# Latent attention: fewer, fuller first-pass tiles, a new order of places, and denominators summed over key tiles by GpSimd

## The chip, the cores and the metric

The kernel runs on the 8 cores of one Trainium2 chip. Each core has a TensorE (PE, with its weight loads as PEld), a VectorE (DVE), a ScalarE (ACT), a GpSimd (POOL), and a SyncE (SP) whose queue issues the transfers. Two cores take one row of the batch of four: both carry the whole row through the stages up to the gated attention, and behind it each keeps half of the token tiles. The metric is device time in microseconds (us) of the slowest core.

## The reference

A chain of residual blocks over x of shape (4, 512, 128): linear attention, a mixture of experts, latent attention, the experts again, then gated attention, a quantized linear layer, capped attention and the linear layer again. The part that the change touches is the third block, latent attention with 16 heads, here cut to its core:

```python
q  = concat(nq @ w_dq_nope, rope(nq @ w_dq_rope))          # 96 wide a head
k1 = concat(ckv @ w_dk_nope, rope(x @ w_krope) / 16)       # latent keys
ks, vs = 32 selected tokens (top_k of x @ w_imp)           # selected keys
kw, vw = x @ w_wink (roped), x @ w_winv                    # window keys
a1 = attn(q, k1, v1, causal=True)
a2 = attn(q, ks, vs, causal=False)
a3 = attn(q, kw, vw, causal=True)
out = (g0 * a1 + g1 * a2 + g2 * a3) @ w_proj               # attn = softmax(q k / sqrt(96)) v
```

## The kernel before, in words

The whole kernel is one launch with one block of instructions per stage. The stage in question is `mla_heads`. Every engine gets its instructions in a fixed order and waits on semaphores.

Heads go in groups of four (`g` = 0 to 3); a group and one kind of keys is a quad, and the eight quads alternate LATENT, WINDOW. In a quad the four heads sit side by side: for the scores each head has 32 of PE's 128 rows (four row tiles at once, banks 0 to 3, one bank a head), for the values each head has 32 of its columns (bank 4 the numerators, bank 5 the denominators). Keys are four tiles of 128; causality leaves a key tile `kt` 512, 384, 256 or 128 queries (`WIDTH`). A quad's scores are made in three units, key tile 0, key tiles 1 and 3, key tile 2; each unit has three parts of 32 rows in float32 (parts 0 to 2) and a fourth that subtracts each query's maximum (part 3, from AUG).

That maximum is the first pass: before a quad's scores, q times k is computed in bf16 once per head and query tile, with the causal mask added by a second matmul (lines L1549 and L1551), and DVE reduces the bank to one number a query (L1805, into NM). The 16 maxima of quad n+1 are spread over quad n, in its gaps. `turn` (L1556) transposes NM, ACT copies it to AUG.

All such side work goes through a ring of two banks, 6 and 7, in one order, `ITEMS`: an item may be put into its bank only when the item two places before it has been read out (`wait_taken`), by DVE or by ACT. Side work is: `q`, `win`, `latent` (the projections of the next group), `ks` (selected keys, L1529 on PE, then six operations on DVE, L1770 to L1785), `pick_scores`, `turn_picked` and `picked` (attention to the selected tokens, L1564, L1569, L1573), `turn`, and the maxima. `gaps_of(n)` lists what stands in each of a quad's nine gaps; `MAXES_IN_GAP` says how many maxima.

ACT takes exponentials of each unit (L1719) and copies the numerators out. POOL zeroes the masked part of each diagonal tile (`cut`, L1882), ropes q and window keys (L1875, L1876), multiplies numerators with inverse denominators (`norm`) and adds the selected part (`join`, L1900). DVE inverts the denominators (`invert`, from L1819) and turns them back (`turn_back`, to L1832). PE's values, numerators and denominators alike, are L1610: the denominators are the same matmul with a stationary block of ones. SP's queue moves q and window keys from the staging tiles (Kp in the names) into QB and KWB, and latent keys into K1B, head by head; a maximum waits for its own head's transfers.

In the rows `big` with L1719 or L1882 is the tile of unit 2's probabilities, `probs` that of units 0 and 1.

Of the kernel before, what the change touches and what calls it, by code (L numbers as in the profile page):

```python
# [31 lines left out]
P = 128  # L32
# [3 lines left out]
NG = 4  # L36
# [1112 lines left out]
FIRST_TILES = [3, 2, 1, 0]  # L1149
GAPS = 9  # L1150
MAXES_IN_GAP = {LATENT: [0, 1, 2, 2, 3, 2, 1, 3, 2], WINDOW: [0, 1, 2, 2, 2, 2, 2, 2, 3]}


def maxima(n):

    return [("max", n, j, i) for j in range(4) for i in FIRST_TILES] if n < len(QUADS) else []


def gaps_of(n):

    g, x = QUADS[n]
    gaps = [[] for _ in range(GAPS)]
    gaps[0].append(("turn", n))
    if g + 1 < NG and x == LATENT:
        for gap, item in ((1, ("q", g + 1, 0)), (2, ("q", g + 1, 1)), (3, ("q", g + 1, 2)), (1, ("latent", g + 1))):
            gaps[gap].append(item)
    elif g + 1 < NG:
        for gap, item in ((1, ("win", g + 1, 0)), (2, ("win", g + 1, 1)), (3, ("win", g + 1, 2)), (7, ("ks", g + 1))):
            gaps[gap].append(item)
    if n == 0:  # L1170
        for gap, item in ((1, ("window_values", 2)), (5, ("vs",)), (6, ("window_values", 3))):
            gaps[gap].append(item)
    if x == LATENT:
        gaps[5].append(("pick_scores", g))
    else:
        gaps[6].append(("turn_picked", g))
        gaps[8].append(("picked", g))
    rest = maxima(n + 1)
    for gap, count in zip(gaps, MAXES_IN_GAP[x]):
        now, rest = rest[:count], rest[count:]  # L1180
        gap[:] = now + gap if ("pick_scores", g) in gap else now[:1] + gap + now[1:]
    return gaps
# [232 lines left out]
def mla_heads(nc, m, mw):  # L1415
# [3 lines left out]
    with ExitStack() as ctx:  # L1419
        s, used = sems(nc, ctx, "mla", "weights_even weights_odd filled vector_took scalar_took plain nope roped cast "  # L1420
                       "moved_q0 moved_q1 moved_q2 moved_q3 moved_win0 moved_win1 moved_win2 moved_win3 "
                       "moved_latent0 moved_latent1 moved_latent2 moved_latent3 scores probs cut read picked_max picked_exp "
# [45 lines left out]
        def last_max(n):  # L1468
            return ("max", n, 3, FIRST_TILES[-1])
# [3 lines left out]
        with nc.Block() as block:  # L1473
# [34 lines left out]
            def _(pe):  # L1508
# [5 lines left out]
                def put(item):  # L1514
# [25 lines left out]
                    elif kind == "max":  # L1540
                        _, n, j, i = item
                        g, x = QUADS[n]
                        if i == FIRST_TILES[0]:
# [5 lines left out]
                        pe.matmul(bank[:, 0:(i + 1) * P], first_q(g)[:, j, i * P:(i + 1) * P], first_k(n)[:, j, 0:(i + 1) * P],  # L1549
# [67 lines left out]
                for item in OPENING:  # L1617
                    put(item)
# [48 lines left out]
            def _(act):  # L1667
# [67 lines left out]
                for n, (g, x) in enumerate(QUADS):  # L1735
# [7 lines left out]
                    if g + 1 < NG:  # L1743
                        cast(n + 2)
# [992 lines left out]
```

## Time and profile before

| what | value |
|---|---|
| median of 3 runs | 687.78 us (687.68 to 688.25) |
| the profiled execution, its own time | 693.67 us |
| its span, slowest core (5) | 691.7 us |
| spans of the eight cores | 674.6 to 691.7 us |
| PE busy | 566.9 us, 82% of the span |
| DVE, ACT, POOL busy | 373.5, 285.6, 103.6 us |

A profile is of one execution and of its slowest core. Busy time of PE holds modelled ends, so what PE really lacks is read from the starts of its instructions and from its waits. Releasers are inferred from semaphores. The stage lies at about 194 to 432 us of core 5.

### The profile page before, as it was taken

Reading aid. Unit: us, or ns where it says so; the run is one execution under the profiler, and the core shown is the slowest. Engines: PE = TensorE matmul, PEld = TensorE weight load, DVE = VectorE, ACT = ScalarE, POOL = GpSimd, SP = SyncE. Lnnn points to the kernel's source line nnn. Section 1 sums busy time; section 2 is a strip of 40 time slices with the busy share of each in tenths; the row PEclk is TensorE's granted clock in tenths of the full one; section 3 lists DMA queues with packets and bytes.
Section 4 is the critical chain, followed back from the end, with each engine's and each line's share of the span. In section 5 each row is a group of like instructions: output and inputs, shape, how many; then the busy total and the mean of one; then the engine's idle time right before and its main releaser. Section 6 shows DMA issues by size and latency. Waiting matters only on the chain. (4 is left out here: it accounts for less than half of the span.)

```text
span 691.7 us, 11872 instructions; the slowest of 8 cores (674.6 to 691.7 us)
## 1 busy us (share of the span) xinstructions
PE 566.9 (82%) x4529; PEld 339.2 (49%) x4529; DVE 373.5 (54%) x971; ACT 285.6 (41%) x542; POOL 103.6 (15%) x113
## 2 busy tenths in 40 slices
PE   6878688897788998998999898558879775799973
PEld 3766354554442433444444355434545444566753
DVE  3667667353755445455446441767733367533346
ACT  2314777552631333423424322277756342254421
POOL 2024001100411222312223311400110000000000
PEclk9996999998797998999999999899999976688885
DMA  9300000002002002000000000000000001100000
GB/s 261 119 1 1 0 2 1 1 1 76 0 20 72 24 9 62 9 23 24 10 24 20 6 1 1 1 0 3 1 1 1 0 1 61 50 2 1 1 0 8
DMA packets 7513, 15.61 MB, mean 23 GB/s; under 512 B 1953, under 2 KB 6433, under 8 KB 7202
## 3 DMA queue, kind: packets, MB, share of 16 engines
q1 hardware_dynamic: 7458, 14.86, 7.1%
q8 instruction: 36, 0.59, 0.4%
q14 instruction: 19, 0.16, 0.1%
HBM read 11.05 MB, written 0.13 MB: 16 GB/s over the span
## 5 line engine op out<-in xcount | busy, mean ns | idle before, releaser
L1805 DVE TENSOR_REDUCE NM<-bank 128x1 bf16<-128x512 f32 (+3 forms) x128 | 60.4, 491 | 83.1 <-PE bank L1551 82.0
L911 DVE TENSOR_REDUCE Qp<-bank 128x1 bf16<-128x128 f32 (+3 forms) x128 | 55.2, 484 | 27.2 <-PE bank L488 26.6
L811 ACT ACTIVATE big<-bank 128x512 f32<-128x512 f32 (+1 forms) x96 | 47.5, 530 | 7.2 <-PE bank L497 6.4
L486 PE MATMUL bank<-Q,QB 128*128 128x128 bf16 (+3 forms) x128 | 34.8, 319 | 7.0 <-DVE Qp L911 5.3
L1719 ACT ACTIVATE probs<-bank 128x1024 f32<-128x1024 f32 x32 | 31.1, 1025 | 21.7 <-PE bank L1593 21.7
L495 PE MATMUL bank<-QB,Q 128*128 128x512 bf16 (+3 forms) x128 | 31.6, 299 | 7.3 <-ACT big L811 7.2
L452 PE MATMUL bank<-X,tables_sb 128*128 128x128 f32 x180 | 25.2, 302 | 4.7 <-PEq L628 1.8
L1551 PE MATMUL bank<-maskqkb,identb 128*128 128x128 bf16 x128 | 28.9, 229 | 0.0
L446 ACT ACT_TABLE_LOAD x17 | 21.8, 1283 | 16.6 <-PEq L161 9.7
L1882 POOL TENSOR_SCALAR_AFFINE_SELECT probs<-probs 128x512 f32<-128x512 f32 x24 | 16.1, 685 | 78.9 <-ACT probs L1719 78.9
L2348 PE MATMUL bank<-probs,PT 128*64 128x128 f32 (+1 forms) x128 | 27.1, 373 | 0.9 <-ACT Q L2397 0.6
L488 PE MATMUL bank<-maskqkb,identb 128*128 128x128 bf16 x128 | 27.7, 229 | 0.0
L1048 ACT ACTIVATE big<-bank 128x512 f32<-128x512 f32 x30 | 16.9, 596 | 26.0 <-PE bank L998 26.0
L452 PEld LDWEIGHTS bank<-X,tables_sb 128*128 128x128 f32 x180 | 23.9, 214 | 6.2 <-issue 5.7
L2351 PE MATMUL bank<-probs,big 128*64 128x128 f32 (+1 forms) x128 | 26.9, 374 | 0.0
L1593 PE MATMUL bank<-Q 32*128 32x512 f32 (+3 forms) x256 | 26.0, 523 | 0.6 <-ACT probs L1719 0.5
L426 POOL COPY A<-g16b 128x512 f32<-128x512 f32 x9 | 5.5, 610 | 139.4 <-DVE g16b L420 139.4
L1549 PE MATMUL bank<-K1B,QB 96*128 96x512 bf16 (+1 forms) x64 | 20.2, 331 | 7.0 <-DVE NM L1805 4.0
L497 PE MATMUL bank<-maskkqb,identb 128*128 128x128 bf16 x128 | 24.5, 219 | 0.0
L495 PEld LDWEIGHTS bank<-QB,Q 128*128 128x128 bf16 x128 | 12.4, 97 | 23.7 <-issue 14.3
L2348 PEld LDWEIGHTS bank<-probs,PT 128*64 128x64 f32 x128 | 18.1, 156 | 9.9 <-issue 5.6
L1593 PE MATMUL bank<-Q,Qp 32*128 32x512 f32 (+3 forms) x256 | 21.8, 452 | 0.8 <-ACT probs L1719 0.8
(436 smaller groups left out, 1315.7 us busy)
## 6 DMA issues: line engine op xcount, KB each, us to landing
weights_sb<-weights SPq DMA_DIRECT2D x1, 4942.0 KB, 22.2
big<-s_weights SPq DMA_DIRECT2D x1, 1856.0 KB, 8.6
QB<-Kp SPq DMA_DIRECT2D x48, 32.0 KB, 1.9
KWB<-Kp SPq DMA_DIRECT2D x48, 32.0 KB, 1.9
big<-m_weights SPq DMA_DIRECT2D x1, 1280.0 KB, 6.5
big<-m_weights SPq DMA_DIRECT2D x2, 640.0 KB, 4.1
tables_sb<-tables SPq DMA_DIRECT2D x1, 665.0 KB, 8.0
K1B<-Kp SPq DMA_DIRECT2D x16, 32.0 KB, 1.9
```

The costliest lines, as they stand in the source:

```text
L452: pe.matmul(bank[:, 0:P], m.ident, m.X[:, 0, :], start=True, stop=True)
L486: pe.matmul(bank[:, 0:(i + 1) * P], q[:, i * P:(i + 1) * P], k[:, 0:(i + 1) * P], start=True, stop=False, skip_group_check=True)
L488: pe.matmul(bank[:, i * P:(i + 1) * P], m.identb[:], m.mask_qk[:], start=False, stop=True, skip_group_check=True).then_inc(done, 1)
L495: pe.matmul(bank[:, at:at + WIDTH[kt]], k[:, kt * P:(kt + 1) * P], q[:, kt * P:SEQ], start=(n == 0), stop=False, skip_group_check=True)
L811: act.activation(probs[:, n % 6, UNIT_AT[u]:UNIT_AT[u] + unit_cols(u)], m.ps[2 + (3 * n + u) % 2][:, 0:unit_cols(u)], ACT.Exp, scale=scale ...
L911: dve.tensor_reduce(q_parts[:, 8 * (n // 2) + 2 * i + n % 2, MAX_COL:MAX_COL + 1], max_bank(m, 4 * n + i)[:, 0:(i + 1) * P], AX.X, ALU.max ...
L1551: mm = pe.matmul(bank[:, i * P:(i + 1) * P], m.identb[:], m.mask_qk[:], start=False, stop=True, skip_group_check=True)
L1593: mm = pe.matmul(m.ps[j][:, at:at + WIDTH[kt]], keys, queries, start=(part == 0 and at_piece == 0), stop=(part == 3), skip_group_check=True)
L1719: act.activation(m.probs[u][:, j:j + 2, 0:cols], X[:, j:j + 2, 0:cols], ACT.Exp, scale=scale).then_inc(s["probs"], 1)
L1805: done = dve.tensor_reduce(m.NM[:, i, 32 * j:32 * j + 1], bank[:, 0:(i + 1) * P], AX.X, ALU.max, negate=True)
L2348: pe.matmul(m.ps[4][r, cols], b.v[g % 2][:, kt, r], p, start=(kt == 0), stop=(kt == NT - 1), skip_group_check=True)
L2351: mm = pe.matmul(m.ps[5][r, cols], m.pick8[:, (8 - g) % 8:(8 - g) % 8 + 64], p, start=(kt == 0 and g == 0), stop=(kt == NT - 1 and g == PA ...
```

## The change

Three things change in `mla_heads`, and one allocation.

1. The first pass. The four 512-wide and the four 384-wide maxima stay one head each. The 256-wide ones are made for two heads in one bank, and the 128-wide ones for four heads in one bank, with one mask matmul for all heads of a bank. A quad has 11 ring items of this kind and not 16, over the same columns. The order is by query tile, widest first, and no longer by head.
2. The places. Eight gaps take the place of nine, and the lists are written out. Unit 0's parts 0 and 1 stand together, unit 2's four parts stand together, `turn` shares gap 0 with a projection, `turn_picked` moves from gap 6 to gap 3 and `picked` from 8 to 5. ACT casts the next window keys before unit 1's exponentials, DVE inverts after gap 2 and turns back after gap 3.
3. The denominators. In quads 0 to 6 POOL adds, in float32, the probabilities of key tiles 1, 3 and 2 over key tile 0's for queries 128 to 511 into a new tile `den_sum`, three additions a quad behind its cuts. PE takes the denominators from it with one 384-wide piece (`denominators`), and from key tile 0 directly for queries 0 to 127 (`first_denominators`). The last quad keeps the old way.
4. `den_sum` takes 8 KB of each partition; `dynamic_dma_scratch_size` is set to 4096.

```diff
+FIRST_PASS = [(3, (j,)) for j in range(4)] + [(2, (j,)) for j in range(4)] + [(1, (0, 1)), (1, (2, 3)), (0, (0, 1, 2, 3))]
...
+        plan = [[("turn", n), ("q", g + 1, 0)], [MAX, ("q", g + 1, 1)], [MAX, ("latent", g + 1)], [MAX, ("q", g + 1, 2)],
+                [MAX, MAX], [("pick_scores", g), MAX], [MAX, MAX], [MAX, MAX, MAX]]
...
+                        for at, j in enumerate(heads):
+                            pe.matmul(tiles[:, at, :], first_q(g)[:, j, i * P:(i + 1) * P], first_k(n)[:, j, 0:cols],
+                                      start=(at == 0), stop=False, skip_group_check=True)
+                        mm = pe.matmul(tiles[:, :, i * P:cols], m.identb[:],
+                                       m.mask_qk[:].unsqueeze(1).to_broadcast([P, len(heads), P]), start=False, stop=True,
                                        skip_group_check=True)
...
+                def denominators(n):
+
+                    pe.wait_ge(s["summed"], 3 * n + 3)
+                    for j in range(4):
+                        mm = pe.matmul(m.ps[5][32 * j:32 * j + 32, P:SEQ], m.ones[:, 0:32], m.den_sum[:, j, P:SEQ],
+                                       start=True, stop=True, skip_group_check=True)
+                    mm.then_inc(s["read"], 1)
...
-                    scores(n, 0, [0])
+                    scores(n, 0, [0, 1])
                     fill(0)
-                    scores(n, 0, [1, 2])
+                    scores(n, 0, [2])
                     fill(1)
                     scores(n, 0, [3])
                     if n:
-                        values(n - 1, 1, [3], [4, 5], True)
-                        values(n - 1, 2, [2], [4, 5], True)
+                        values(n - 1, 1, [3], True)
+                        values(n - 1, 2, [2], False)
+                        denominators(n - 1)
...
                     if n:
                         act.wait_ge(s["read"], 3 * (n - 1) + u + 1)
+                        act.wait_ge(s["summed"], 3 * (n - 1) + u + 1)
...
+                def add(n, u):
+                    pool.wait_ge(s["cut"], cuts_count(n, u))
+                    for kt, at in UNITS[u]:
+                        if kt == 0:
+                            continue
+                        to = m.den_sum[:, :, kt * P:SEQ]
+                        before = m.probs[0][:, :, P:SEQ] if kt == 1 else to
+                        if kt == 1:
+                            if n:
+                                pool.wait_ge(s["read"], 3 * n)
+                        else:
+                            pool.wait_ge(s["summed"], 3 * n + (1, 0, 2, 1)[kt])
+                        pool.tensor_tensor(to, before, m.probs[u][:, :, at:at + WIDTH[kt]], ALU.add).then_inc(s["summed"], 1)
...
                     cut(n, 1)
+                    if n != LAST:
+                        add(n, 1)
                     if x == WINDOW:
                         join(g)
                     cut(n, 2)
+                    if n != LAST:
+                        add(n, 2)
```

On PE, the end of the window quad of group 1, before: `ks` (L1529) stands between maxima, and `picked` (L1573) after two more of them.

```order
L1593 MATMUL bank<-AUG1,onesb 128x256 x4
L1610 MATMUL bank<-probs,PT 32x384 x4
L1610 MATMUL bank<-probs,ones 32x384 x4
L1549 MATMUL bank<-K1B,QB 128x128
L1551 MATMUL bank<-maskqkb,identb 128x128
L1529 MATMUL bank<-probs,big 128x32 x3
L1549 MATMUL bank<-K1B,QB 128x512
L1551 MATMUL bank<-maskqkb,identb 128x128
L1549 MATMUL bank<-K1B,QB 128x384
L1551 MATMUL bank<-maskqkb,identb 128x128
L1573 MATMUL bank<-Y,big 128x512
```

The same place of the changed kernel (its lines L1546 and L1548 are the maxima, L1591 the scores, L1608 the values, L1522 `ks`):

```order
L1591 MATMUL bank<-AUG1,onesb 128x256 x4
L1522 MATMUL bank<-probs,big 128x32 x3
L1546 MATMUL bank<-K1B,QB 128x384
L1548 MATMUL bank<-maskqkb,identb 128x128
L1546 MATMUL bank<-K1B,QB 128x256 x2
L1548 MATMUL bank<-maskqkb,identb 128x2x128
L1608 MATMUL bank<-probs,PT 32x384 x4
L1546 MATMUL bank<-K1B,QB 128x256 x2
L1548 MATMUL bank<-maskqkb,identb 128x2x128
L1546 MATMUL bank<-K1B,QB 128x128 x4
L1548 MATMUL bank<-maskqkb,identb 128x512
```

`ks` now follows unit 2's scores directly, `picked` has gone ahead of them, the denominators of this place are gone, and the narrow tiles of several heads share a bank.

On POOL, the window quad of group 1 before, from the cut of unit 0 on:

```order
L1882 AFFINE_SELECT probs<-probs 128x4x128
L1875 TENSOR_TENSOR K1<-K1,big 128x512
L1876 TENSOR_TENSOR K1<-K1,big 128x512
L1891 TENSOR_TENSOR Aall<-A,R 128x512
L1882 AFFINE_SELECT probs<-probs 128x4x128 x2
L1900 TENSOR_TENSOR Aall<-Aall,big 128x512
L1882 AFFINE_SELECT big<-big 128x4x128
```

And of the changed kernel (L1901 is the cut, L1916 the addition, L1933 the join):

```order
L1901 AFFINE_SELECT probs<-probs 128x4x128
L1894 TENSOR_TENSOR K1<-K1,big 128x512
L1895 TENSOR_TENSOR K1<-K1,big 128x512
L1924 TENSOR_TENSOR Aall<-A,R 128x512
L1901 AFFINE_SELECT probs<-probs 128x4x128 x2
L1916 TENSOR_TENSOR den_sum<-probs 128x4x384
L1916 TENSOR_TENSOR den_sum<-den_sum,probs 128x4x128
L1933 TENSOR_TENSOR Aall<-Aall,big 128x512
L1901 AFFINE_SELECT big<-big 128x4x128
L1916 TENSOR_TENSOR den_sum<-den_sum,big 128x4x256
```

Two additions stand between the cuts of unit 1 and the join, and the third behind the cut of unit 2.

## Rows read from the trace of the kernel before

**Rows 1.** The cores view: span and granted clock, slowest and fastest core.

```profile
core 5: 691.7 us, clock 0.894
...
core 6: 674.6 us, clock 0.919
```

**Rows 2.** Page, part 1: busy us of each engine (share of the span).

```profile
PE 566.9 (82%) x4529; PEld 339.2 (49%) x4529; DVE 373.5 (54%) x971; ACT 285.6 (41%) x542; POOL 103.6 (15%) x113
```

**Rows 3.** Windows from 195 to 432 us, the whole stage: their sum.

```profile
sum 237.00, PE 213.04 PEld 101.41 DVE 113.89 ACT 78.41 POOL 58.34; mean PE 23.67 PEld 11.27 DVE 12.65 ACT 8.71 POOL 6.48
```

**Rows 4.** Waits of PE, 216 to 425 us: us in total, times, longest.

```profile
PE bank L1549 <- DVE NM L1805: 5.1, 14, 0.5
PE bank L1573 <- DVE NM L1805: 3.8, 3, 1.4
PE bank L1610 <- POOL big L1882: 2.1, 1, 2.1
```

**Rows 5.** Windows at three ends of window quads; the clock follows the counts.

```profile
270.00:279.00 9.00, 7.27 (x32) 2.77 (x36) 2.64 (x7) 1.17 (x2) 1.85 (x2) 0.62 0.30 89
...
326.00:335.00 9.00, 7.56 (x38) 2.75 (x38) 2.71 (x6) 1.17 (x2) 1.85 (x2) 0.81 0.04 9
...
372.00:381.00 9.00, 7.50 (x78) 3.59 (x76) 4.90 (x14) 2.93 (x5) 2.45 (x3) 1.00 0.16 41
```

**Rows 6.** Timeline of PE, pieces of values L1610: start us, us, instruction.

```profile
299.49 0.85 PE L1610 MATMUL bank<-probs,B 128*32 128x384 f32 x8
300.15 0.83 PE L1610 MATMUL bank<-probs,ones 128*32 128x384 f32 x8
```

**Rows 7.** Timeline of PE, end of a latent quad.

```profile
300.98 0.22 PE L1551 MATMUL bank<-maskqkb,identb 128*128 128x128 bf16 x1
301.04 0.38 PE L1549 MATMUL bank<-KWB,QB 96*128 96x512 bf16 x1
...
302.80 0.22 PE L1551 MATMUL bank<-maskqkb,identb 128*128 128x128 bf16 x1
302.95 1.14 PE L1593 MATMUL bank<-Q,Qp 32*128 32x512 f32 x8
```

**Rows 8.** Timeline of PE in a window quad: the ring's longest wait.

```profile
326.93 1.12 PE L1573 MATMUL bank<-Y,big 128*128 128x512 f32 x2 [1.20 <-DVE NM L1805]
```

**Rows 9.** Lines by form of DVE: the widest and the narrowest maximum.

```profile
L1805 DVE TENSOR_REDUCE NM<-bank 128x1 bf16<-128x512 f32 x32 | 22.2, 693 | 40.3 <-PE bank L1551 40.3
...
L1805 DVE TENSOR_REDUCE NM<-bank 128x1 bf16<-128x128 f32 x32 | 9.4, 294 | 25.5 <-PE bank L1551 25.2
```

**Rows 10.** Timelines: POOL over a latent quad, ACT at unit 1's exponentials.

```profile
294.06 1.22 POOL L1882 TENSOR_SCALAR_AFFINE_SELECT probs<-probs 128x512 f32<-128x512 f32 x2
300.75 0.63 POOL L1882 TENSOR_SCALAR_AFFINE_SELECT big<-big 128x512 f32<-128x512 f32 x1 [5.47 <-ACT big L1719]
310.03 1.04 POOL L1882 TENSOR_SCALAR_AFFINE_SELECT probs<-probs 128x512 f32<-128x512 f32 x1 [8.64 <-ACT probs L1719]
...
316.14 1.94 ACT L1719 ACTIVATE probs<-bank 128x1024 f32<-128x1024 f32 x2 [0.50 <-PE bank L1593]
```

**Rows 11.** Timelines of DVE and POOL: one operation alone, and beside POOL.

```profile
177.52 0.35 DVE L1350 SCALAR_TENSOR_TENSOR R<-big,own,tables_sb 128x128 f32<-128x128 f32 x1
...
181.74 1.25 DVE L1350 SCALAR_TENSOR_TENSOR R<-big,own,tables_sb 128x128 f32<-128x128 f32 x1
...
181.59 1.26 POOL L1404 TENSOR_TENSOR Q<-Q,tables_sb 128x512 f32<-128x512 f32 x1
```

**Rows 12.** Timeline of DVE: selected keys in a window quad.

```profile
325.39 0.19 DVE L1777 TENSOR_TENSOR KS<-KS,KS_sin 128x32 f32<-128x32 f32 x1
...
325.72 0.56 DVE L1785 TENSOR_TENSOR probs<-KS,tables_sb 128x384 f32<-128x384 f32 x1
```

**Rows 13.** Timelines of SyncE's queue (SPq) and DVE in the opening.

```profile
202.63 7.31 SPq L1487 DMA_DIRECT2D QB<-Kp  x12
...
214.76 1.94 DVE L1805 TENSOR_REDUCE NM<-bank 128x1 bf16<-128x512 f32 x4 [0.59 <-PE bank L1551]
```

More of the change, by code:

```diff
@@ L1148 @@
 QUADS = [(g, x) for g in range(NG) for x in (LATENT, WINDOW)]
-FIRST_TILES = [3, 2, 1, 0]
-GAPS = 9
-MAXES_IN_GAP = {LATENT: [0, 1, 2, 2, 3, 2, 1, 3, 2], WINDOW: [0, 1, 2, 2, 2, 2, 2, 2, 3]}
+LAST = len(QUADS) - 1
+GAPS = 8
+FIRST_PASS = [(3, (j,)) for j in range(4)] + [(2, (j,)) for j in range(4)] + [(1, (0, 1)), (1, (2, 3)), (0, (0, 1, 2, 3))]
+MAX = ("max",)
 def maxima(n):
-    return [("max", n, j, i) for j in range(4) for i in FIRST_TILES] if n < len(QUADS) else []
+    return [("max", n, i, heads) for i, heads in FIRST_PASS] if n < len(QUADS) else []
@@ L1173, in gaps_of @@
[L1173 to L1182, printed above, removed]
+    if x == LATENT:
+        plan = [[("turn", n), ("q", g + 1, 0)], [MAX, ("q", g + 1, 1)], [MAX, ("latent", g + 1)], [MAX, ("q", g + 1, 2)],
+                [MAX, MAX], [("pick_scores", g), MAX], [MAX, MAX], [MAX, MAX, MAX]]
+    else:
+        plan = [[("turn", n), ("win", g + 1, 0)], [("win", g + 1, 1), MAX], [MAX, ("win", g + 1, 2)], [MAX, ("turn_picked", g)],
+                [MAX, MAX], [MAX, ("picked", g), MAX], [("ks", g + 1), MAX, MAX], [MAX, MAX]]
@@ L1185 @@
+    if n == 0:
+        for gap, item in ((3, ("window_values", 2)), (4, ("window_values", 3)), (6, ("vs",))):
+            plan[gap].append(item)
+    rest = iter(maxima(n + 1))
+    gaps = [[next(rest, None) if item == MAX else item for item in gap] for gap in plan]
+    new = ("q", "win", "latent", "ks")
+    return [[item for item in gap if item and not (item[0] in new and item[1] == NG)] for gap in gaps]
 OPENING = [("q", 0, 0), ("q", 0, 1), ("q", 0, 2), ("latent", 0), ("pick",), ("ks", 0), ("window_values", 0),
@@ L1421, in mla_heads @@
                        "moved_q0 moved_q1 moved_q2 moved_q3 moved_win0 moved_win1 moved_win2 moved_win3 "
-                       "moved_latent0 moved_latent1 moved_latent2 moved_latent3 scores probs cut read picked_max picked_exp "
+                       "moved_latent0 moved_latent1 moved_latent2 moved_latent3 scores probs cut read summed picked_max picked_exp "
                        "picked_sum picked_rden picked_scaled ks_parts ks_ready num_out den_out rden rden_wide spread "
@@ L1596, in scores, with values @@
                         mm.then_inc(s["scores"], 1)
-                def values(n, u, tiles, banks, last):
+                def values(n, u, tiles, last):
                     g, x = QUADS[n]
@@ L1607, in values @@
                         at = dict(UNITS[u])[kt]
-                        for bank in banks:
+                        for bank in (4, 5) if n == LAST else (4,):
                             for j in range(4):
@@ L1615, in values, with first_denominators @@
                         mm.then_inc(s["read"], 1)
+                def denominators(n):
[4 more added lines that the diff above has]
+                    mm.then_inc(s["read"], 1)
+                def first_denominators(n):
+                    for j in range(4):
+                        mm = pe.matmul(m.ps[5][32 * j:32 * j + 32, 0:P], m.ones[:, 0:32], m.probs[0][:, j, 0:P],
+                                       start=True, stop=True, skip_group_check=True)
+                    mm.then_inc(s["read"], 1)
                 for item in OPENING:
@@ L1803, in take @@
                     else:
[L1804 to L1806 removed]
+                        _, _, i, heads = item
+                        tiles = bank[:, 0:(i + 1) * P * len(heads)].rearrange("p (j c) -> p j c", j=len(heads))
+                        to = m.NM[:, i, :].rearrange("p (j r) -> p j r", r=32)[:, heads[0]:heads[-1] + 1, 0]
+                        done = dve.tensor_reduce(to, tiles, AX.X, ALU.max, negate=True)
                     done.then_inc(taken(item), 1)
```

62 lines of the change are left out of this document (27 added, 35 removed).

## The prediction, made before the changed kernel was run

> **What bounds the kernel now.** The cores first: the slowest has 691.7 us at a mean clock of 0.894, the fastest 674.6 at 0.919 [rows 1]. They do the same work here, so the time is that of the core that the clock treats worst, and a saving counts if all cores have it. Then the page: PE is busy 82% of the span, POOL 103.6 us of it [rows 2]. The change lies in one stage, so I read that: in 237 us of it PE is busy 213, DVE 114, ACT 78, POOL 58 [rows 3]. PE sets the pace; the reader is to look for what PE does and for what it waits. The waits of PE between 216 and 425 us have eleven rows, which add to 18.6 us; three are shown [rows 4]. Of these 3.4 are at the stage's end, where PE waits for the last cut (the 2.1 shown) and for exponentials. The other 15.2 are waits on the ring, nearly all for a maximum that DVE has yet to take. Last, the clock: after two of three window quads' ends it falls to 1.2 GHz for some us, mean 0.62 over 9 us at 270 and 0.81 at 326, but it stays at 2.4 GHz over the same place at 372 [rows 5].
>
> **Denominators.** Two 384-wide pieces, numerators and then denominators, start 0.66 us after each other [rows 6]. That is 1.7 ns a column, so 0.22 for 128, 0.44 for 256 and 0.88 for 512. A quad's denominators were 512 + 384 + 256 + 128 = 1,280 columns, 2.2 us; now they are 384 + 128 = 512 columns, 0.88. The removed 768 are 0.66 + 0.44 + 0.22 = 1.32 us, in seven quads 9.2 us. All of it is on PE's own path, as PE is never ahead by more than the waits above. Bounds: 9.2 at the most; less by what turns into a wait.
>
> **Order of pieces.** From a mask matmul to the next whole-array matmul it is 0.06 us, from a mask matmul to a piece in row tiles 0.15 [rows 7]: a change of tiling costs about 0.09. Counted in the two orders, a quad had 19 such changes and has 17. In eight quads that is 16 x 0.09 = 1.4 us. The five maxima fewer save no columns, since the wide mask streams the same ones; what they save is hand-overs.
>
> **Ring waits.** A 512-wide maximum takes DVE 0.69 us, a 128-wide one 0.29 [rows 9]; 128 columns more cost 0.13, so a 384-wide one 0.56. Four heads' narrow tiles in one bank take 0.69 and not 4 x 0.29. DVE's work per quad falls from 7.9 to 7.1 us, which is off the path; on the path is the run of maxima with nothing between. Before, a latent quad ended in five in a row; now it ends in three, and a window quad in two. Waits that I still find in the new order: at a latent quad's end the third maximum needs the first one's bank, whose 0.69 on DVE starts 0.2 after PE's last column, while PE has 0.4 of the second to do: 0.5, and 0.3 in small ones. In a window quad `ks` and a 384-wide maximum hold DVE some 1.9 (1.4 from its first operation to the end of L1785 at 326.3, 0.56), while PE has a maximum and 0.7 of values to do and starts late: 0.3, and 0.3 again at the last place. The longest wait of before, 1.20 us of `picked` behind two maxima and `ks` [rows 8], goes: `picked` now has scores around it. Left are 4 x 0.8 + 3 x 0.6 = 5.0, and some 0.7 that I may have missed: gain 15.2 - 5.7 = 9.5. Bounds: at least 4 (the three long waits at `picked`, 3.8 by rows 4), at most 13.
>
> **What POOL takes on.** The trace has no 4 x 384 addition. A 512-element one with two inputs from SBUF takes 1.26 us [rows 11]; the additions have 1,536, 512 and 1,024 elements, so by proportion 3.8 + 1.3 + 2.5 = 7.6 us a quad, 53 us in all. Is it hidden? In a latent quad POOL's cuts of unit 1 end at 294.06 + 1.22 = 295.28. The first two additions end 5.1 later, at 300.4, and the cut of unit 2 stood at 300.75 anyway. Then 0.63 and 2.5: `den_sum` is ready at 303.9. The next quad's first cut is at 310.03 [rows 10]; PE's `denominators` come some 3 us ahead of it, as exponentials of 1.94 us [rows 10] and their start lie between. Slack 3 us, 2 when the quad is shorter. In a window quad the join adds 1.3, but `picked` has moved ahead of unit 2's scores, and I find the same slack of 2 to 3 us. Behind the additions on POOL's queue are the cut of unit 2 (PE reads it a quad later), the next cut of unit 0, and rope, which the cast waits for; each has over 2 us. ACT's new wait on `summed` is for sums made a quad earlier: nothing. Transfers: a maximum now needs head 3's transfers three places after head 0's, but in the steady state they land over 5 us earlier. So this is costed at nothing; the cover is POOL's idle time, and without it PE would wait up to 7.6 us a quad.
>
> The Trainium skill, GPSIMD Engine Reference, section Engine selection, says not to give two-input elementwise work to GpSimd, which is about twice as slow at it as VectorE. It speaks against the change; by its measured figure of 4,497 ns for 2,048 elements the three additions would be estimated at 6.7 us a quad, within the same slack.
>
> **What the additions do to DVE.** Here I see a loss. The same DVE operation with two SBUF inputs, 128 wide, takes 0.35 us alone and 1.25 while POOL's addition of 1.26 runs; it ended as that one ended (182.99 against 182.85) [rows 11]. DVE's maxima read PSUM and are free of this. But L1777 and L1785 of `ks` read SBUF twice [rows 12], and in before POOL was idle there. In the new order `ks` follows unit 2's scores directly, some 3 us after the cuts of unit 1, just when the 3.8 us addition runs. I put L1777 0.8 us late, and L1785, behind the second addition, 1.2 more: 2.0 us, in which DVE takes no maximum. The ring is at its tightest there, so PE waits them too: 3 window quads x 2.0 = 6.0 us. Bounds 0 and 3 x 3.8 = 11.4.
>
> The Trainium skill, SBUF, section SBUF: two separate sides, calls the pair of ports that these two engines share an exclusive lock, held for the whole instruction; by that rule the delay is as in the sum, and the trace's 1.25 agrees.
>
> **The opening.** 16 maxima become 11, but the first four now need heads 0 to 3 at once. The twelve transfers of q are issued from 202.63 to 209.94 and the last lands some 1.9 later, near 211.5. From there four 0.69, four 0.55 and four 0.69 less overlap end at about 216.5; DVE's last maxima of before ended at 216.7 [rows 13]. Taken as nothing, bounds -1.5 and +0.5.
>
> **The clock.** The fall at 270 cost 0.38 x 9 = 3.4 us, that at 326 0.19 x 9 = 1.7 [rows 5]. They stand behind the wait at `picked`. If no wait of that size is left, they go: 5.1 us. With 2.0 us of waiting at `ks` I expect them to stay, and take nothing.
>
> **The sum.** 9.2 + 1.4 + 9.5 - 6.0 = 14.1 us. The profiled execution took 693.67 us by its own clock, 2.0 above its span; 14.1 less is 679.6. The median of the runs is 5.9 below the profiled one; from 687.8 it is 673.7 us.
>
> **The rivals.**
> *A. `ks` meets no addition, or the wait is absorbed.* The time of `ks` is worked out to 1 us only, and the addition lasts 3.8. Then 9.2 + 1.4 + 9.5 and the clock's 5.1: 25.2 less, 662.6 us. For it speaks that the wait of before, and with it the clock's fall, surely moves; against it that POOL is busy there for 5 of 7 us.
> *B. The gain in waits is small.* New waits take the place of the old ones, at projections, which are two DVE operations as wide as the widest maximum, 1.4 us, with one maximum between, and behind the cast before unit 1's exponentials. With the lower bound of 4 the sum is 9.2 + 1.4 + 4 - 6 = 8.6, with two more collisions (DVE's COPY and `scale_picked`) some 6: 679 to 682 us.
> *C. Slower: POOL falls behind.* Its place is PE's wait before `denominators`, with all of PE's queue behind it. The slack is 2.5 us and the gain of the sum 14.1 / 7 = 2.0 a quad, so this decides once the additions take 7.6 + 4.5 = 12.1 us a quad, 3.9 ns an element against 2.5 in the row (1.26 us for 512). At 13 us PE waits 2.9 a quad, the kernel is 7 x 0.9 = 6 us slower: 694. For it speaks that the trace has no addition over four strided rows; against it, no two-input operation of POOL in it strays from 1.3 us.
> *D. No change.* Only if PE were not the bound of the stage; 90% busy speaks against.
>
> **How the numbers follow.** The forecast, with 668 to 678 as its own range, 0.50. A 0.22, B 0.20, C 0.05, D 0.03. The clock in later stages shifts with time and may move the slowest core by 2 to 3 us either way. The range 662 to 681 holds the first, most of A and most of B. A measurement of this kernel tells 0.2%, 1.4 us, from no change: faster 0.92, within 0.2% 0.03, slower 0.05.
>
> **What the profile would show.** Denominators: 7 pieces of 384 and 7 of 128 from ones, none of 256 except in the last quad. Additions of 3.8, 1.3, 2.5 us, and no wait of PE for POOL except at the end. `ks` operations of over 1 us, followed by waits of PE on DVE of 1 to 2 us in three window quads: right for the forecast; at 0.2 us, rival A. Clock at 2.4 GHz from 225 us on: A. The prediction is wrong if PE waits before the `den_sum` piece, or if the ring's waits stay at 15.

## The result, and the profile after

The changed kernel takes 659.24 us (median of four runs, 658.0 to 659.66) against 687.78: a ratio of 0.958, with a 95% interval of 0.956 to 0.960. Some executions of any of these kernels run slower as a whole, at a lower granted clock on the cores of one die, and the medians here and below leave them out. The forecast was 673.7 us with a range of 662 to 681, so it is wrong: the sign is right, and the gain, 28.5 us, is twice the 14.1 of the sum. The profiled execution took 658.0 us, its slowest core 656.3. The slowest and the fastest core:

```profile
core 2: 656.3 us, clock 0.912
...
core 7: 650.5 us, clock 0.922
```

The cores are closer together than before, and the slowest has a mean clock of 0.912 and not 0.894 [rows 1]. Most of that is not the change's doing. In the profile of before, cores 4 and 5 spend 260 us behind the stage and the other six 246 to 248; over 600 to 640 us core 5 has a granted clock of 0.81 and core 3 of 0.98:

```profile
600.00:640.00 40.00, 38.72 (x257) 26.67 (x258) 14.94 (x33) 18.74 (x37) 0.00 (x0) 0.81 0.01 1
```

```profile
600.00:640.00 40.00, 38.82 (x313) 28.55 (x312) 18.07 (x41) 20.53 (x41) 0.00 (x0) 0.98 0.00 1
```

So core 5, from which the prediction's rows were read, is slowest by what happens in the last stage. In `mla_heads` it is one of the faster ones, 238.0 us against a median of 240.4.

Part 1 of the page of the changed kernel:

```profile
PE 539.2 (82%) x4377; PEld 329.6 (50%) x4377; DVE 373.9 (57%) x931; ACT 285.2 (43%) x542; POOL 153.8 (23%) x134
```

Against [rows 2] PE has 28 us less, POOL 50 us more, and the others are as they were. This is what the text of the change leads one to expect. Now the waits of PE between 216 and 404 us, the same part of the stage as in [rows 4] (us in total, times, longest):

```profile
PE bank L1546 <- DVE NM L1824: 7.1, 8, 1.7
PE bank L1546 <- DVE KS L1791: 1.0, 3, 0.3
PE bank L1591 <- ACT probs L1734: 0.8, 2, 0.6
PE bank L1518 <- DVE big L1782: 0.7, 1, 0.7
PE bank L1532 <- DVE NM L1824: 0.6, 1, 0.6
PE bank L1529 <- DVE NM L1824: 0.4, 1, 0.4
```

They add to 10.6 us where those of before added to 18.6. The waits at `pick_scores`, `picked` and the last cut are gone. What is left lies mainly in one place. The timeline of PE at the end of the window quad of group 1 (start us, us, instruction, [idle before, released by]):

```profile
313.43 0.86 PE L1522 MATMUL bank<-probs,big 128*128 128x32 f32 x6
...
314.83 0.39 PE L1546 MATMUL bank<-K1B,QB 96*128 96x256 bf16 x2 [0.32 <-DVE KS L1791]
...
315.26 0.85 PE L1608 MATMUL bank<-probs,PT 128*32 128x384 f32 x8
317.80 0.39 PE L1546 MATMUL bank<-K1B,QB 96*128 96x256 bf16 x2 [1.69 <-DVE NM L1824]
```

PE waits 1.69 us for a maximum, behind `ks` (L1522). The same stretch on DVE, and on POOL:

```profile
314.88 0.69 DVE L1794 TENSOR_TENSOR KS<-KS,KS_sin 128x32 f32<-128x32 f32 x1
...
315.71 1.57 DVE L1802 TENSOR_TENSOR probs<-KS,tables_sb 128x384 f32<-128x384 f32 x1
```

```profile
312.08 3.43 POOL L1916 TENSOR_TENSOR den_sum<-probs 128x1536 f32<-128x1536 f32 x1
315.60 1.26 POOL L1916 TENSOR_TENSOR den_sum<-den_sum,probs 128x512 f32<-128x512 f32 x1
316.82 1.58 POOL L1933 TENSOR_TENSOR Aall<-Aall,big 128x512 f32<-128x512 f32 x1
```

L1794 took 0.69 instead of 0.19 us and ended at 315.57, as the addition ended at 315.51; L1802 took 1.57 instead of 0.56 [rows 12], 0.42 past the end of the next addition at 316.86. POOL paid as well: the join took 1.58 where 1.27 is usual. This is the collision that the prediction priced at 2.0 us a window quad: the two operations are late by 0.50 and 1.01 us, 1.5 together, and PE waits 1.69. The clock follows it. Windows behind the three places (us, busy of PE, PEld, DVE, ACT, POOL, then the granted clock):

```profile
270.00:279.00 9.00, 8.84 (x51) 3.07 (x54) 4.33 (x8) 0.60 (x2) 3.59 (x3) 0.81 0.20 71
318.00:327.00 9.00, 8.90 (x58) 3.10 (x60) 4.34 (x8) 0.86 (x2) 3.32 (x3) 0.81 0.02 5
366.00:375.00 9.00, 8.67 (x74) 3.31 (x77) 2.88 (x6) 3.00 (x4) 3.56 (x4) 0.81 0.01 2
```

Three falls of 0.19 x 9 = 1.7 us each, where before had 3.4, 1.7 and none on this view's core [rows 5] (3.4, 3.4 and none in the median of the cores).

POOL's additions by form, over the stage, and the two that bound the slack in a latent quad, with PE's piece that needs them:

```profile
L1916 POOL TENSOR_TENSOR den_sum<-probs 128x1536 f32<-128x1536 f32 x7 | 24.0, 3433 | 0.6
L1916 POOL TENSOR_TENSOR den_sum<-den_sum,big 128x1024 f32<-128x1024 f32 x7 | 16.4, 2346 | 0.6
...
L1916 POOL TENSOR_TENSOR den_sum<-den_sum,probs 128x512 f32<-128x512 f32 x7 | 8.9, 1268 | 0.5
```

```profile
343.00 2.34 POOL L1916 TENSOR_TENSOR den_sum<-den_sum,big 128x1024 f32<-128x1024 f32 x1
```

```profile
350.15 0.83 PE L1619 MATMUL bank<-den_sum,ones 128*32 128x384 f32 x8
```

3.43 + 1.27 + 2.35 = 7.05 us a quad (7.6 were predicted). In this quad the sums are ready at 345.34, 4.8 us before PE's piece starts. PE never waits for POOL in this window. The last quad of the stage, the end of it in before and in the changed kernel:

```profile
424.73 1.01 PE L1610 MATMUL bank<-big,PT 128*32 128x256 f32 x8 [2.10 <-POOL big L1882]
```

```profile
403.78 0.64 PE L1608 MATMUL bank<-big,PT 128*32 128x256 f32 x8
```

The 2.10 us for the last cut are gone. Nothing in the prediction's sum stands for that.

### The profile page after: what moved, and what is told of

The parts are those of the page before. It is cut to its first block and busy times, and to the rows that moved or that the text cites. A ratio compares the mean times of both kernels' runs of the same rounds, so it can differ in the third digit from the quotient of the medians.

```text
span 656.3 us, 11556 instructions; the slowest of 8 cores (650.5 to 656.3 us)
## 1 busy us (share of the span) xinstructions
PE 539.2 (82%) x4377; PEld 329.6 (50%) x4377; DVE 373.9 (57%) x931; ACT 285.2 (43%) x542; POOL 153.8 (23%) x134
## 5 line engine op out<-in xcount | busy, mean ns | idle before, releaser
L1824 DVE TENSOR_REDUCE NM<-bank 128x1 bf16<-128x512 f32 (+3 forms) x88 | 54.7, 642 | 33.5 <-PE bank L1548 32.8
L1901 POOL TENSOR_SCALAR_AFFINE_SELECT probs<-probs 128x512 f32<-128x512 f32 x24 | 14.8, 634 | 71.7 <-ACT probs L1734 71.7
L452 PE MATMUL bank<-X,tables_sb 128*128 128x128 f32 x180 | 26.8, 315 | 4.7 <-PEq L628 1.8
L452 PEld LDWEIGHTS bank<-X,tables_sb 128*128 128x128 f32 x180 | 25.7, 227 | 6.5 <-issue 6.2
L488 PE MATMUL bank<-maskqkb,identb 128*128 128x128 bf16 x128 | 27.8, 229 | 0.0
L1699 ACT CAST AUG<-bank 128x512 bf16<-128x512 f32 x8 | 4.7, 585 | 53.2 <-PE bank L1554 53.2
L1591 PE MATMUL bank<-Q 32*128 32x512 f32 (+3 forms) x256 | 27.3, 559 | 0.2 <-ACT probs L1734 0.2
L1546 PE MATMUL bank<-K1B,QB 96*128 96x512 bf16 (+3 forms) x64 | 17.3, 332 | 10.4 <-DVE NM L1824 8.4
L495 PEld LDWEIGHTS bank<-QB,Q 128*128 128x128 bf16 x128 | 12.6, 99 | 23.8 <-issue 14.7
L1916 POOL TENSOR_TENSOR den_sum<-probs 128x1536 f32<-128x1536 f32 x7 | 24.0, 3433 | 0.6
L2385 PE MATMUL bank<-probs,PT 128*64 128x128 f32 (+1 forms) x128 | 22.6, 329 | 1.2 <-DVE probs L2487 0.6
L1548 PE MATMUL bank<-maskqkb,identb 128*128 128x128 bf16 (+2 forms) x88 | 22.6, 256 | 0.0
L2388 PE MATMUL bank<-probs,big 128*64 128x128 f32 (+1 forms) x128 | 22.4, 329 | 0.0
```

The costliest lines, as they stand in the source:

```text
L452: pe.matmul(bank[:, 0:P], m.ident, m.X[:, 0, :], start=True, stop=True)
L488: pe.matmul(bank[:, i * P:(i + 1) * P], m.identb[:], m.mask_qk[:], start=False, stop=True, skip_group_check=True).then_inc(done, 1)
L495: pe.matmul(bank[:, at:at + WIDTH[kt]], k[:, kt * P:(kt + 1) * P], q[:, kt * P:SEQ], start=(n == 0), stop=False, skip_group_check=True)
L1548: mm = pe.matmul(tiles[:, :, i * P:cols], m.identb[:], m.mask_qk[:].unsqueeze(1).to_broadcast([P, len(heads), P]), start=False, stop=True, ...
L1591: mm = pe.matmul(m.ps[j][:, at:at + WIDTH[kt]], keys, queries, start=(part == 0 and at_piece == 0), stop=(part == 3), skip_group_check=True)
L1824: done = dve.tensor_reduce(to, tiles, AX.X, ALU.max, negate=True)
```

## How the experiments are read

The change touches one stage, and the clock of the others differs from core to core and from execution to execution. So each kernel is compared by its stage `mla_heads`: from the first to the last matmul of it on each core, and the median over the eight cores. It is divided at the first exponentials of each quad. The time in front of it is 193 to 196 us in all kernels and the time behind it 246 to 250 us on most cores. "Clock" is the sum of (1 - granted clock) over the stage, what the throttle took. All values are us, worked out from the profiled execution of each kernel, and good to about 0.1. Quads are counted from 0, so window quad 3 is the one of group 1.

| kernel | opening | window quad 3 | latent quad 4 | window quad 5 | last quad | stage | clock |
|---|---|---|---|---|---|---|---|
| before | 32.9 | 30.3 | 25.0 | 25.1 | 22.1 | 240.4 | 14.1 |
| e7, the new first pass alone | 32.0 | 25.2 | 23.1 | 22.7 | 22.1 | 219.3 | 5.7 |
| e2, GpSimd's sums alone | 32.6 | 29.6 | 23.8 | 27.4 | 22.0 | 233.3 | 14.0 |
| e4, all but sharing | 32.9 | 29.1 | 24.0 | 25.7 | 18.0 | 229.0 | 17.8 |
| e1, all but GpSimd's sums | 30.9 | 22.7 | 24.2 | 20.7 | 18.0 | 211.3 | 4.4 |
| after | 30.4 | 24.7 | 22.9 | 22.9 | 18.0 | 211.9 | 9.2 |
| e6, an addition doubled | 30.7 | 27.9 | 22.9 | 26.0 | 21.4 | 224.0 | 15.8 |
| e10, `picked` late | 30.7 | 26.9 | 22.9 | 23.8 | 22.1 | 220.4 | 12.7 |
| e8, e1 with `ks` early | 30.6 | 21.3 | 25.1 | 19.3 | 18.0 | 209.7 | 4.2 |
| e3, after with `ks` early | 30.7 | 20.0 | 23.8 | 18.1 | 18.0 | 201.2 | 4.2 |
| e11, e3 and the opening by head | 29.7 | 20.0 | 23.8 | 18.1 | 18.0 | 200.2 | 4.2 |

## The experiments

When the first four (e1 to e4) ran, the kernel before spread from 688.8 to 740.7 us. So of their totals only the profiled ones are given, and what is said of them rests on the stage.

**e1, denominators back on TensorE, all else as changed.**

```diff
-                        for bank in (4, 5) if n == LAST else (4,):
+                        for bank in (4, 5):
...
-                    if n != LAST:
-                        add(n, 1)
```

> The changed kernel with one part undone: the denominators are made by PE from all four key tiles again, GpSimd adds nothing, and the order and the shared banks stay. Theory: PE gets 768 columns a quad back, 7 x 1.32 = 9.2 us, but the operations of ks on VectorE no longer wait for an addition, so PE's waits of 0.3 + 1.7 us in three window quads go (6 us) and with them the three falls of the clock behind them (some 2 us each): 9.2 - 6 - 6 = about 3 us faster than the changed kernel, 655 to 660 us; the ks operations take 0.2, 0.2 and 0.56 us. Rival: the waits at ks come from the order and not from GpSimd; then they stay and the kernel takes 668 us.

Profiled 659.1 us, inside the 655 to 660 of the theory, but not the 3 us faster that it was built on: the stage is 211.3, the same as with GpSimd's sums. PE's waits behind `ks` and the three falls of the clock go, as the theory has it. The operations of `ks` take 0.49, 0.18 and 0.56 us and not 0.2, 0.2 and 0.56, since in its new place the first of them meets a cut of POOL (0.63 us): a smaller collision that needs no addition. In the changed kernel the third part of the change gains nothing net: a latent quad takes 1.3 us more without it (24.2 against 22.9), a window quad 2.1 less (22.7 against 24.7).

**e2, GpSimd's sums alone, in the old order.**

```diff
-                        values(n - 1, 2, [2], [4, 5], True)
+                        values(n - 1, 2, [2], [4], False)
+                        denominators(n - 1)
...
+                    if n != LAST:
+                        add(n, 1)
```

> The kernel before with the third part of the change alone: GpSimd adds the probabilities, PE takes the denominators from den_sum, order and first pass are the old ones. Theory: 9.2 us fewer on PE; the first addition ends before ks is asked for in the old order, so ks costs little more, but the join and the cut of unit 2 come behind the additions; 677 to 680 us against 688. Rival: the waits in the old order grow by what PE saves, no more than 3 us faster, 685 us.

Profiled 680.0 us, the upper end of what the theory gave. The ratio is 0.985 with an interval of 0.968 to 1.001, which does not tell it from no change; the stage is 7.1 us shorter. Latent quad 4 gains 1.3 us. Window quad 5 loses 2.3, but it lost no clock in before and loses 3.4 us here; without the clock it gains 1.1.

**e3, `ks` in gap 0 of the window quad.**

```diff
-        plan = [[("turn", n), ("win", g + 1, 0)], [("win", g + 1, 1), MAX], [MAX, ("win", g + 1, 2)], [MAX, ("turn_picked", g)],
-                [MAX, MAX], [MAX, ("picked", g), MAX], [("ks", g + 1), MAX, MAX], [MAX, MAX]]
+        plan = [[("turn", n), ("ks", g + 1), ("win", g + 1, 0)], [("win", g + 1, 1), MAX], [MAX, ("win", g + 1, 2)], [MAX, ("turn_picked", g)],
+                [MAX, MAX], [MAX, ("picked", g), MAX], [MAX, MAX], [MAX, MAX]]
```

> The changed kernel with ks moved from gap 6 to gap 0 of each window quad, between turn and the first window projection, where GpSimd has ended its additions and has no cut yet. Theory (the pair of ports held by the long addition is what delays ks): its operations take 0.2, 0.2 and 0.56 us, PE's waits of 1.7 us after the values of unit 1 go in three quads, and the clock no longer falls at their ends: 3 x (1.7 + 0.3 + 2) = 12 us less, minus some 2 us of small waits at the new place: 649 us. Rival: the waits come from the run of maxima at the quad's end and stay; 657 to 659 us.

The total, 657.7 us, is that of the rival, and the stage, 201.2, is that of the theory: 10.7 us shorter. DVE's tile view of it shows the last operation of `ks` back at its undisturbed time (min, median and max ns):

```profile
L1802 DVE TENSOR_TENSOR probs<-KS,tables_sb x2: 557/558/560, 250.2 to 294.0; 128x384 f32<-128x384 f32 x2
```

Where the 10.7 us went in the total is seen far behind the change, in the last stage. The same window of core 2 in this execution and in a later one of the same kernel (e12):

```profile
560.00:600.00 40.00, 38.73 (x254) 28.41 (x255) 16.41 (x45) 16.22 (x32) 0.00 (x0) 0.79 0.00 1
```

```profile
560.00:600.00 40.00, 37.90 (x279) 28.51 (x278) 18.96 (x51) 18.18 (x37) 0.28 (x2) 0.91 0.00 1
```

The granted clock is 0.79 in one and 0.91 in the other. Six of the eight cores had this in e3, at a cost of some 10 us (258 us behind the stage, 248 on the other two cores). It is no property of this kernel: the profile of before has it on cores 4 and 5 (260 us), that of e4 on the same two (258). e12 decides what the total is without it.

**e4, the new places and GpSimd's sums, but no sharing** (16 maxima, the shared ones replaced by single ones in the same place).

```diff
+FIRST_PASS = [(i, (j,)) for i in (3, 2, 1, 0) for j in range(4)]
+SHARES = [1] * 8 + [2, 2, 4]
```

> The changed kernel with its first pass split again into 16 items, one head a bank, in the same places (the shared items become runs of 2, 2 and 4). Theory: the runs at the quads' ends are bound by hand-overs; eight narrow maxima take VectorE 4 x 0.42 + 4 x 0.29 = 2.85 us where three wide ones take 2.1, and PE waits for each second one: 0.8 to 1 us in each of seven quads, 665 to 666 us. Rival: ks and its delay set the end of a window quad and the latent quads' ends are hidden: within 2 us of the changed kernel, 661.

Profiled 682.7 us, stage 229.0: far over both values. The order of the tiles, widest first, and the places stay here; only the sharing goes. Without it 17.1 us of the 28.5 are lost, 8.6 of them clock. This was the first sign that the mis-sized term is the sharing.

**e7, the new first pass alone**, in the nine old gaps and with the denominators on TensorE.

```diff
-FIRST_TILES = [3, 2, 1, 0]
-MAXES_IN_GAP = {LATENT: [0, 1, 2, 2, 3, 2, 1, 3, 2], WINDOW: [0, 1, 2, 2, 2, 2, 2, 2, 3]}
+MAXES_IN_GAP = {LATENT: [0, 1, 1, 1, 2, 1, 1, 2, 2], WINDOW: [0, 1, 1, 1, 2, 1, 2, 1, 2]}
```

> The kernel before, with its nine gaps, its places and its denominators on TensorE, but with the first pass of the change: eleven maxima a quad, shared banks, widest tiles first. All numbers are the median over the cores of the length of the stage mla_heads: 240.4 us before, 211.9 after, 229.0 in the new places without sharing. Theory S, sharing is worth its 17 us in either order of places: stage 222 to 226, opening near 30.4 (from 32.9), the stage's tail still 22.1 because picked stays last; total 670 to 674 us. Rival P, it needs the new places, since hand-overs pile up wherever maxima follow each other: stage 234 or more, total 681 or more.

668.4 us (ratio 0.973, 0.969 to 0.977), stage 219.3: the theory's direction, and 3 us past its range. The new first pass is worth 21.1 us by itself. The edit holds two things, the shared banks and the order by tile and not by head; no run has the new order without sharing in the old gaps, so how the 21.1 divide is not shown. That sharing is most of it is suggested by e4, where it alone is worth 17.1. All of PE's waits between 216 and 410 us:

```profile
PE bank L1553 <- DVE NM L1812: 4.2, 14, 0.5
PE bank L1615 <- POOL big L1888: 2.1, 1, 2.1
PE bank L1598 <- ACT probs L1724: 1.7, 4, 0.7
PE bank L1539 <- DVE big L1770: 0.4, 1, 0.4
PE bank L1615 <- DVE big L1825: 0.2, 1, 0.2
```

8.6 us against 18.6, `picked` and `pick_scores` no longer among them though they stand in their old gaps; the 2.1 for the last cut stays. 10 us less waiting and 8.4 us less clock make 18.4 of the 21.1.

**e8, e1 with `ks` early** (the edits of e1 and e3 together).

> The changed kernel with two edits at once: denominators on TensorE as before, and ks in gap 0 of the window quad. With GpSimd's sums the same place of ks gave a stage of 201.2 us; with denominators on TensorE and ks late it was 211.3. Theory: once ks meets no addition, GpSimd's sums are worth the full 768 columns a quad, 9 us, so this stage is 209 to 211 us, and moving ks is worth nearly nothing where no addition runs. Rival: the early place of ks is itself what gains, whoever makes the sums; then this stage is 201 to 204 us.

658.3 us (0.960, 0.956 to 0.963), stage 209.7, inside the theory's range. Where no addition runs, the place of `ks` is worth 1.6 us (211.3 to 209.7); where it does, 10.7. And once `ks` is out of the way, GpSimd's sums are worth 209.7 - 201.2 = 8.5 us.

**e6, the widest addition made twice.**

```diff
+                        if kt == 1:
+                            pool.tensor_tensor(to, before, m.probs[u][:, :, at:at + WIDTH[kt]], ALU.add).then_inc(s["twice"], 1)
+                            pool.wait_ge(s["twice"], n + 1)
```

> The changed kernel with the widest addition, 4 x 384, made twice in quads 0 to 6: GpSimd has 3.4 us more a quad, nothing else changes. Theory by the slack of 2 to 3 us that I read before the den_sum piece: TensorE now waits about 1 us a latent quad and more in a window quad, where ks is held up longer too (its last operation over 3 us instead of 1.6): stage 211.9 plus 7 to 14, so 219 to 226 us. Rival: the additions have over 3.4 us of slack and ks ends with the same addition as now: stage 212 to 214 us.

670.1 us (0.977, 0.974 to 0.981), stage 224.0: as the theory has it in size, but by one half of its mechanism only. PE's longest waits in it, from 216 to 418 us:

```profile
PE bank L1546 <- DVE NM L1824: 13.4, 7, 3.8
PE bank L1619 <- POOL den_sum L1919: 1.8, 1, 1.8
```

The latent quad is not longer (22.9): its slack held 3.4 us more. PE waits for `den_sum` once, in the last quad, which is 3.4 us longer by it (1.8 of wait and 1.7 of clock). The rest of the loss, 9 us, is in the window quads, where PE waits up to 3.8 us behind `ks`. The last operation of `ks` on DVE in this kernel, and the second copy of the long addition on POOL:

```profile
315.87 3.72 DVE L1802 TENSOR_TENSOR probs<-KS,tables_sb 128x384 f32<-128x384 f32 x1
```

```profile
315.76 3.42 POOL L1919 TENSOR_TENSOR den_sum<-probs 128x1536 f32<-128x1536 f32 x1
```

The same operation takes 0.56 us alone, 1.57 beside the addition of 1.26, and 3.72 beside the one of 3.42. Each time it ends 0.4 us behind the end of the addition, so the delay is as long as the addition.

**e10, `picked` back at the end of the window quads.**

```diff
-                [MAX, MAX], [MAX, ("picked", g), MAX], [("ks", g + 1), MAX, MAX], [MAX, MAX]]
+                [MAX, MAX], [MAX, MAX], [("ks", g + 1), MAX, MAX], [MAX, MAX, ("picked", g)]]
```

> The changed kernel with picked moved from gap 5 to the end of gap 7 of every window quad, its place before. Theory: the tail of the stage, from the last quad's first exponentials, goes from 18.0 back to about 22.1 us, as TensorE waits some 2 us for the last cut behind the late join and the clock falls behind it; in the other three window quads picked costs a wait behind two maxima of 0.5 us: stage 211.9 + 4 + 1.5, so 216 to 219 us. Rival: the early place of picked gains nothing, the new tail is from the other moves: stage 212 to 213 us.

669.5 us (0.976, 0.972 to 0.979), stage 220.4, 1.4 over the range. The last quad goes back to 22.1 us as expected, 2.1 of wait for the cut and 1.7 of clock. The other window quads lose 4.1 us together, not 1.5, and 1.7 of that is clock. With `picked` gone from ahead of it `ks` comes earlier in the long addition, and its L1794 takes 1.61 us and not 0.69; the longest wait on a maximum is 2.6 us.

**e13, e12, e11: the changed kernel, e3 again, and e3 with the first maxima of quad 0 made head by head**, side by side.

```diff
+    order = sorted(FIRST_PASS, key=lambda tile: (tile[0] < 2, tile[1][0] if tile[0] > 1 else 0)) if n == 0 else FIRST_PASS
```

> The changed kernel again, beside the two that follow, so that their totals can be compared on one chip. Expected: a ratio to before of 0.956 to 0.960 and a stage of 212 us, as in its first run.

> The changed kernel with ks in gap 0 of the window quad, the same kernel as e3. Its stage was 201.2 us against 211.9. Theory: the 10.7 us reach the total wherever the clock of the last stage stays at full speed, so 646 to 650 us and a ratio to before of 0.943 or less. Rival: the last stage at a granted clock of 0.81, which takes some 10 us and which six of eight cores showed in the first run, comes with this kernel, and the total is 656 to 658 us, about that of the changed kernel.

> As the kernel with ks early, but in the first pass of quad 0 alone the 512-wide and 384-wide maxima are made head by head, not tile by tile. Theory: head 0's transfers land about 5 us before head 3's, so the first pass starts earlier and the opening, from the stage's start to the first exponentials, goes from 30.65 us to 29 or less; stage 199 to 200 us. Rival: the narrow shared tiles at the end need all heads anyway, and VectorE's reductions fill the time from the last landing; then 30.6 us and a stage of 201 us.

| kernel | median us | ratio to before | 95% interval |
|---|---|---|---|
| e13, the changed kernel | 658.35 | 0.9575 | 0.955 to 0.960 |
| e12, `ks` early | 649.46 | 0.9436 | 0.941 to 0.947 |
| e11, and the opening by head | 646.67 | 0.9399 | 0.937 to 0.943 |

e13 repeats the first run (stage 211.9). e12 settles e3: moving `ks` alone is worth 8.9 us of the total and 10.9 of the stage (201.0), and the lower clock of the last stage did not come with it. e11 has the lowest median. Its opening is 0.8 to 1.0 us shorter, less than the 1.6 that the theory asked, so of its 2.8 us over e12 only 0.8 are seen in the stage; the intervals of the two ratios overlap.

## Why the prediction was wrong

The step that failed is the size of the term of ring waits: 9.5 us, with bounds of 4 and 13, and 1.4 for the order of pieces. The runs show 19.4 us for the two together. The second step is the clock, put at 0, which gave 4.9 us. That fewer hand-overs save time was named rightly; what they are worth was not. The listed waits that the term was counted from fell by 10.5 us (15.2 to 4.7 in e1), near the 9.5. What it lacks is what stands outside that list: gaps too short to be listed, the wait for the last cut, which was set aside, and the opening. The chain before, e7, e1, after splits the 28.5 us of the stage:

| step | stage | of it clock | without clock | prediction |
|---|---|---|---|---|
| new first pass (before to e7) | -21.1 | -8.4 | -12.7 | -9.5 (waits) and -1.4 (pieces) |
| new places (e7 to e1) | -8.0 | -1.3 | -6.7 | in the same terms |
| GpSimd's sums with `ks` beside them (e1 to after) | +0.6 | +4.8 | -4.2 | -9.2 and +6.0 |

Against the sum of 14.1 us the stage gained 14.4 more: 8.5 by waits and pieces, 4.9 by the clock and 1.7 since the collision cost 4.3 and not 6.0, less 0.7 by the denominators.

*Denominators, 9.2.* Right: 8.5 where nothing disturbs them (e8 to e3).

*`ks` beside the additions, +6.0.* The mechanism is as predicted: L1794 and L1802 are late, by 0.50 and 1.01 us, where 0.8 and 1.2 were expected, and PE's wait of 1.69 stands behind them. Without the clock the step e1 to after is -4.2, so the collision costs some 8.5 - 4.2 = 4.3 us. With the 4.8 of clock that it brings, 9.1, and it takes the whole gain of the additions. I had written that the falls stay and priced this at nothing, since the base had them too. But the new first pass alone takes them out of the window quads (5.7 us are left in e7, 4.0 in the opening and 1.7 in the last quad; 4.4 in e1, all in the opening), and the additions bring three of 1.7 back. So the zero for the clock was two errors of opposite sign, -9.7 and +4.8. The size was off as well: the falls of 3.4 and 1.7 us in [rows 5] are those of core 5, and most cores lost 3.4 twice and 1.7 more in the last quad. And the falls do not simply stand behind the wait at `picked`: window quad 5 has the same waits, and seven of the eight cores have no fall in it.

The Trainium skill, SBUF — State Buffer, section SBUF: two separate sides, calls the port pair that the two engines share a lock held for the whole instruction. The traces agree: one and the same operation takes 0.56 us alone, and 1.57 and 3.72 where it ends just behind an addition.

*Ring waits, 9.5 and 1.4.* The new first pass and the places without the clock are 19.4 us against 10.9. The parts of the difference:
- The tail of the stage, 2.3 us and 1.7 of clock. I had read the 2.1 us row for the last cut [rows 4] and set it aside as "at the stage's end". It is `picked` at the end of gap 8 that makes the join late, and the join that makes the cut late; the change moves `picked` to gap 5 also in the last quad. e10 shows it: with `picked` alone put back, the 2.1 us of wait return.
- The opening, 1.0 us and 1.2 of clock (32.9 in before, 30.9 in e1), where I had nothing, with 1.5 as bound.
- Gaps that the list of waits doesn't hold. PE at the end of latent quad 4 in before:

```profile
355.51 0.22 PE L1551 MATMUL bank<-maskqkb,identb 128*128 128x128 bf16 x1
355.84 0.34 PE L1549 MATMUL bank<-KWB,QB 96*128 96x384 bf16 x1
356.01 0.22 PE L1551 MATMUL bank<-maskqkb,identb 128*128 128x128 bf16 x1
356.51 0.28 PE L1549 MATMUL bank<-KWB,QB 96*128 96x256 bf16 x1 [0.28 <-DVE NM L1805]
356.63 0.22 PE L1551 MATMUL bank<-maskqkb,identb 128*128 128x128 bf16 x1
356.98 0.23 PE L1549 MATMUL bank<-KWB,QB 96*128 96x128 bf16 x1
```

From a mask's start to the next maximum's it is 0.33, 0.50 and 0.35 us where 0.06 is the undisturbed step [rows 7], and only one of the three is in the list, with 0.28. So in a run of maxima a hand-over costs PE 0.3 to 0.4 us over that step, and 0.3 even where no wait is reported. Sharing takes five hand-overs out of each quad. Latent quad 4 loses no clock in either kernel and takes 25.0 us in before and 23.1 in e7. The listed waits in it are 1.5 and 0.3 us, so 0.7 came from gaps that no list shows. For the stage: e7's 12.7 us without the clock, and 0.7 more that its opening lost, less the 10.0 of listed waits leave 3.4, most of it in the latent quads.
- The listed ring waits themselves. e1 has 4.7 us of them left, and I had expected 5.7: 1.0.

Together 7.7 of the 8.5; the last 0.8 I can't place, and no run tests the 1.4 for pieces by itself. The upper bound of 13 came from the listed waits alone, and so did not bound it.

*What POOL takes on, 0.* Right: 7.05 us a quad, hidden, with 4.8 us of slack in a latent quad and not 2 to 3 (e6 adds 3.4 and the quad doesn't move). Rival C is refuted in the steady state; e3 and e6 show where it would begin, at the last quads, with waits of 0.5 and 1.8 us.

The Trainium skill, GPSIMD Engine Reference, section Engine selection, advises against two-input work on GpSimd. By the figure in the section Elementwise — side-by-side cycle accounting of the same page, 4,497 ns for 2,048 elements, an estimate for an addition of 1,536 elements is 3.4 us, and the trace has 3.43: it agrees. Yet the sums gain 8.5 us, as the engine was idle and TensorE was not; their cost is what they do to VectorE's two-input operations beside them.

*The rivals.* Rival A's price, 662.6, was nearest, but not for its reason: `ks` did meet the additions. B is refuted: the only new waits are those behind `ks`, and the list fell from 18.6 to 10.6 us. D, no change, is out by the result.

What stays open: how much of e7's gain is the order of the tiles and not the sharing; why e11 gains more in the total than in its stage; and when the last stage gets the lower clock (six cores in e3, none in e12, the same kernel). Other ways to split a shared bank were not tried.

## What to carry to other kernels

Where an engine feeds another through two banks, count the hand-overs and not only the waits that the profile lists: read the step from start to start, since gaps of 0.3 us fall through the list, and give the clock a term and a range of its own, read from more than one core. Before moving two-input work to GpSimd, look at which operations of VectorE with two SBUF inputs stand beside it; moving one such operation away was worth 8.9 us here, about as much as the additions that had disturbed it. And a wait at the stage's end belongs in the sum like any other.

## What the hardware showed that was not expected

- A fall of the clock to 1.2 GHz goes with PE's waits, but their size does not fix it. With 0.9 us of listed waits a window quad (e7), or 0.3 (e1), none lost any clock on any core; with 2.0 (the changed kernel) quads 1, 3 and 5 each lost 1.7 us on every core. In before these quads have 2.7 to 3.0 us of listed waits on all cores, and yet five cores lose 3.4, 3.4 and 0 us in them, core 5 loses 3.4, 1.7 and 0, core 4 loses 1.7, 0 and 0, and core 6 loses 0, 0 and 3.4.
- In all three window quads of the changed kernel POOL's join, which follows the addition beside L1802, took 1.58 us; in e3, where `ks` is elsewhere, it took 1.27. The delay between DVE and POOL goes both ways.
- An addition is not needed for it: in e1 the first operation of `ks` with two SBUF inputs took 0.49 us and not 0.19 beside POOL's cut of 0.63, which has one input.
- A DVE maximum over four heads' narrow tiles in one bank takes 0.70 us, as one 512-wide one (lines by form of the stage of the changed kernel):

```profile
L1824 DVE TENSOR_REDUCE NM<-bank 128x1 bf16<-128x512 f32 x32 | 22.1, 691 | 25.6 <-PE bank L1548 25.6
...
L1824 DVE TENSOR_REDUCE NM<-bank 128x4 bf16<-128x512 f32 x8 | 5.6, 698 | 0.8 <-PE bank L1548 0.3
```
